# DLRM tower with one-hot table reads: three tables' blocks for tiles 2 to 5 divided in two, and tile 0's transposes placed behind single picks

### What does this kernel compute?

```python
e = jnp.stack([tbl_0[ids[:, 0]], ..., tbl_25[ids[:, 25]]], axis=1)
all_emb = jnp.concatenate([bottom_output[:, None, :], e], axis=1)
gram = jnp.einsum('bfd,bgd->bfg', all_emb, all_emb)
z = gram[:, _TRIU_I, _TRIU_J].reshape(2048, -1)
h = jnp.concatenate([z, r_bottom_output], axis=1)
h = jnp.maximum(h @ W_top1 + b_top1, 0.0)
h = jnp.maximum(h @ W_top2 + b_top2, 0.0)
y = h @ W_top3
```

### Which lines change?

The blocks [2..5] of the hot tables with numbers 2, 3 and 7 become [2, 3] and [4, 5]. The picks of such a table in tile 1's window have two tiles instead of four, and three two-tile picks are added in tile 3's window: 47 picks in place of 44. In the first window a turn stands behind each pick from the second on, where before there was one behind the second, fourth and sixth, and two more at the end.

```diff
-ODD_A, ODD_B = [2, 4, 8, 12], [2, 6, 10]
+ODD_A, ODD_B = [2, 4, 8, 12], [2, 4, 6, 10]
 EVEN_A, EVEN_B = [0, 3, 7, 11, 14], [0, 2, 5, 9, 13]
-STARTS = [ODD_A, ODD_A, ODD_B, ODD_B, EVEN_A, EVEN_A, EVEN_A, [0, 2, 6, 10, 14], EVEN_B, EVEN_B]
+STARTS = [ODD_A, ODD_A, ODD_B, ODD_B, EVEN_A, EVEN_A, EVEN_A, [0, 2, 4, 6, 10, 14], EVEN_B, EVEN_B]
...
             for k, x in enumerate(picks):
-                steps += [x] + (rows[k // 2:k // 2 + 1] if k % 2 == 1 else [])
+                steps += [x] + (rows[k - 1:k] if k > 0 else [])
             first, second = picks_from(2)[:2]
-            return steps + rows[len(picks) // 2:] + [("gram", 0, 0), first, ("gram", 0, 1), second]
+            return steps + rows[len(picks) - 1:] + [("gram", 0, 0), first, ("gram", 0, 1), second]
```

### What does the profiler show before the change?

How to read it: one execution, slowest core, us unless ns; L and a number is a source line. 1 busy time by engine, 2 the same in 40 slices (tenths; PEclk the granted TensorE clock), 3 DMA queues, 4 the chain that set the end, 5 groups by cost and what they waited for, 6 DMA issues and landing times.

```text
span 381.3 us, 12761 instructions
## 1 busy us (share of the span) xinstructions
PE 347.9 (91%) x5800; PEld 299.2 (78%) x5800; DVE 226.5 (59%) x183; ACT 132.4 (35%) x235; POOL 260.8 (68%) x280
## 2 busy tenths in 40 slices
PE   0777799899999999999999999999999989988985
PEld 0766687678788878878888878879888968977875
DVE  4799389999475665769666384657436613610221
ACT  2761453333251515124152424205252515244100
POOL 6777778777777777777777777777777777771000
PEclk9999899999999999999999999999999989999999
DMA  7984224466222631226312352226322632254130
GB/s 190 246 222 119 55 51 108 120 175 152 71 58 65 133 102 51 69 54 135 97 51 71 86 144 59 67 53 130 101 58 71 133 97 55 67 128 105 36 60 1
DMA packets 44602, 36.69 MB, mean 96 GB/s; under 512 B 33325, under 2 KB 38391, under 8 KB 44549
## 3 DMA queue, kind: packets, MB, share of 16 engines
q1 hardware_dynamic: 34169, 17.79, 19.9%
q0 software_dynamic: 8704, 17.84, 18.0%
q10 hardware_dynamic: 1675, 0.26, 0.4%
HBM read 29.67 MB, written 6.20 MB: 94 GB/s over the span
## 4 chain that ended last, share of the span: by engine, by line
PE 79%; DVE 8%; DMA 5%; issue 3%; ACT 2%; SPq 1%; DVEq 0%; ACTq 0%
PE featP L591 17%; PE featP L592 16%; PE workP L624 14%; PE workP L645 11%; PE workP L660 8%; PE featP L607 7%; DVE onehot L435 5%; PE workP L641 4%; DVE hot_lo L450 3%; PE idsP L564 2%; DMA embT<-table 2%; DMA scratch<-gram 1%; DMA w_sb<-table 1%; DMA zT<-scratch 1%; PE workP L673 1%
## 5 line engine op out<-in xcount | busy, mean ns | idle before, releaser
L364 POOL DMA_INDIRECT rows<-table,idx_all x272 | 259.9, 956 | 84.1 <-issue 81.0
L435 DVE TENSOR_TENSOR onehot<-idsP,rowid 125x1536 fp32r<-125x1536 f32 (+4 forms) x115 | 188.2, 1688 | 28.4 <-PE featP L592 27.4
L591 PE MATMUL featP<-onehot,hot_hi 125*128 125x512 f32 (+2 forms) x406 | 145.5, 367 | 14.6 <-DVE hot_lo L450 7.3
L592 PE MATMUL featP<-onehot,hot_lo 125*128 125x512 f32 (+2 forms) x406 | 141.1, 356 | 0.0
L591 PEld LDWEIGHTS featP<-onehot,hot_hi 125*128 125x128 f32 x406 | 78.6, 194 | 25.3 <-DVE hot_lo L450 7.6
L592 PEld LDWEIGHTS featP<-onehot,hot_lo 125*128 125x128 f32 x406 | 78.8, 194 | 7.4
L624 PEld LDWEIGHTS workP<-embT 128*32 128x32 f32 x4096 | 46.9, 109 | 24.3 <-issue 21.5
L624 PE MATMUL workP<-embT 128*32 128x27 f32 x4096 | 57.0, 195 | 8.8 <-issue 2.9
L497 ACT COPY hotT<-featP 128x512 f32<-128x512 f32 (+3 forms) x49 | 22.7, 473 | 95.1 <-PE featP L592 95.1
L645 PE MATMUL workP<-zT,w_sb 126*128 126x256 f32 (+1 forms) x216 | 49.1, 364 | 0.5 <-DMA zT<-scratch 0.4
L521 ACT COPY embT<-hotT 128x512 f32<-128x512 f32 (+1 forms) x44 | 35.7, 876 | 34.5 <-PE workP L624 27.4
(11 more groups left out here) (32 smaller groups left out, 96.1 us busy)
## 6 DMA issues: line engine op xcount, KB each, us to landing
scratch<-gram SPq DMA_DIRECT2D x28, 189.0 KB
rows<-table,idx_all POOLq DMA_INDIRECT x272
zT<-scratch SPq DMA_DIRECT2D x21, 126.0 KB
embT<-table SPq DMA_DIRECT2D x2, 560.0 KB
w_sb<-table SPq DMA_DIRECT2D x2, 560.0 KB
botT<-bottom SPq DMA_DIRECT2D x8, 128.0 KB, 2.4
w_sb<-w SPq DMA_DIRECT2D x1, 1024.0 KB
w_sb<-table SPq DMA_DIRECT2D x2, 448.0 KB
```

The lines of the kernel that those rows point to most:

```text
L364: nc.gpsimd.indirect_dma_start(rows[:, slot, m, :], None, tables[(COLD + HOT)[GROUP * g + m]], bass.IndirectOffsetOnAxis(ap=idx_all[:, k, ...
L435: nc.vector.tensor_tensor(onehot[:, j % 3, 0:hi - lo, 0:cols], idsP[0:HP, p % 2, 0:cols].unsqueeze(1).to_broadcast([HP, hi - lo, cols]), r ...
L591: nc.tensor.matmul(acc, hot_hi[n][:, c, :], columns, start=c == 0, stop=False)
L592: last = nc.tensor.matmul(acc, hot_lo[n][:, c, :], columns, start=False, stop=c == CUT[n] - 1)
```

### How long did it take before?

| | |
|---|---|
| median of 3 runs | 383.84 us (380.0 to 386.48) |
| profiled execution | 383.29 us, span 381.3 us |
| PE busy | 347.9 us (91%) |
| DVE busy | 226.5 us (59%) |
| ACT busy | 132.4 us (35%) |
| POOL busy | 260.8 us (68%), x280 |
| granted TensorE clock | 0.991 mean |

### Did it help?

The edit cost 3.4% of the run time.

The changed kernel takes 395.87 us (median of 4 runs, 395.13 to 396.76); the kernel before takes 384.53 us (median of 4 runs taken beside it). The ratio is 1.0336, 95% interval 1.024 to 1.0433: slower.

A forecast was written before the change was run, and what follows sets the result against it. Only PE's idle time counted as gain, with VectorE busy throughout tile 1's window and PE nearly full in tile 3's. Terms 1.0 + 0.5 + 1.0 - 1.7 gave a 0.8 us gain: 383.0 us, range 379.5 to 386.5.

The forecast's parts named there:

- The first window's end: End of tile 0's window: one ScalarE copy left instead of three, so the first gram starts about 1.0 us earlier.
- The extra 0.5 us for a spared low clock: Behind PE's pause at the end of tile 0's window: a shorter pause may spare part of the lower clock, 0.5 us.
- Tile 1's window: Between 60 and 70 us: halved first pick brings the last hot table about 2.1 us forward; 1.0 of 2.3 us idle regained.
- The price of the added matmuls: 104 two-tile matmuls for 52 four-tile ones (0.5 us), three id spreads (0.4 us), some eight chunk starts (0.1 us each): 1.7 us.
- The way named for the other side: Early turns hold three banks, delaying first-window picks; added picks run at VectorE's pace in tile 3's window: 4 us more, 388 us.

### Why was the prediction wrong?

The prediction was 383.0 us, no real change; measured were 395.87 us, 11.3 us over the kernel before timed beside it. About two thirds of that are side effects outside of what the change computes. Three more picks made the load of the picks' ids 47 rows instead of 44, and this load alone cost 3.6 us when put into the kernel before (387.0 against 383.4 us); with 48 rows in the changed kernel the excess over the kernel before fell from 11.3 to 8.7 us. The 113 more instructions of TensorE (55 matmuls, 55 weight loads, 3 waits) moved every later border between the blocks of 16,384 bytes in which its program is loaded; moved back to where they were, with tiny matmuls in idle time, the excess fell from 8.7 to 3.6 us (387.8 us, ratio 1.0074, 1.0031 to 1.0118). These tiny matmuls move all borders, the early ones too; the profiles show 2.6 us of it in the last stretch. What is left belongs to the split itself, which moved work out of a stretch where it gave back little and into one where TensorE was nearly full.

Point by point:

- **The first window's end (gain of 1.0 us expected): right in size, but not kept.** With 48 rows the first gram started at 41.60 us with the new places of the turns and at 42.77 us with the old ones. At the end both took the same time, 392.1 us. The extra 0.5 us for a spared low clock did not show: the clock of the stretch from 40 to 52 us, with the first gram unit in it, was 0.86 after and 0.86 before.
- **The start (left out of the sum): the step that failed first.** The sum has no term for the work ahead of the first pick, so it took it as unchanged; the prediction did not ask what else has one row for each pick. The load of ids landed near 9.2 us instead of 3.4 us, the first table's data behind it, and the first pick began 4.1 us later. What the trace shows is that the 47 packets start one by one, 0.08 us apart, over 5.4 us, with at most 2 under way at once, and 44 or 48 all within 0.6 us, with 12 and 16 under way. The Trainium skill, in "DMA: Bandwidth & Descriptors", section "Why a DMA increments its semaphore by 16 and not by 1", says that such a copy is split over the largest number of engines up to 16 that divides its outer size, and that 127 partitions thus go over one; by that rule 44 rows use 11, 47 use one and 48 use 16. The numbers of packets under way at once (12, 2 and 16) agree with it, give or take one.
- **Tile 1's window (idle time of 1.0 us taken back): failed.** The last hot table did come earlier, as foreseen: ScalarE began it 22.5 us after the first gram unit instead of 25.0. And the window did shrink: with 47 rows, PE reached tile 1's second gram unit 2.7 us earlier than before in spite of the start. Of this nothing was kept, since PE stopped there for 2.96 us (0.54 us before) and then ran at a lower clock (0.78 from 80 to 82 us and 0.68 from 82 to 86 us, 1.00 before). Both kernels left that unit near 82 us. The next block of PE's instructions began to load only at 78.23 us, behind the tower's weights. With 48 rows and the weights issued after that unit, the pause was gone and tile 2's first gram unit came at 89.2 us instead of 94.6 us (97.6 us in the kernel before).
- **The price of the added matmuls (1.7 us): near, but it was the wrong question.** PE's time from tile 2's second to tile 3's second gram unit grew from 21.0 to 27.9 us, 6.9 us, where the prediction had counted on some 6 us moved in and at most 1.7 us added. But work that is moved is only free if the stretch that it leaves becomes as much shorter. Here the end of that stretch was set by the weights and the instruction block behind them: with 48 rows it took 53.0 us from the first gram unit to tile 2's first, instead of 54.8 us, and 48.1 us with the weights issued late. So of the 6 us, 1.8 were won and all were paid, since PE was nearly full where they went.
- **Tile 4's window (not in the sum): 2.9 us.** It has two parts. Its first gram unit took 3.5 us instead of 1.9, by several stops of 0.1 to 0.5 us inside it for which no semaphore accounts; what causes them stays open. The other 1.2 us is the way of the pair products through `scratch`. VectorE walks through its list in order, and the added one-hots, together with those of the next window, put its copy of tile 3's second gram unit at 135.86 us, 4.1 us after that unit's start (1.9 before). The write to `scratch` follows the copy, and the tower's first layer waited 0.99 us for the way back, where before it did not wait. In the kernels that came there sooner this wait was longer: 2.85 us with 48 rows and the weights late, 2.26 us with 48 rows and the tiny matmuls, and both ran at a clock of 0.50 behind it. That the order of VectorE is the reason is read from the timelines; no run moved the copy alone.
- **The end (not in the sum).** From tile 14's second gram unit on, 40.9 us against 36.9 us, by pauses in which PE waits for no semaphore. With the borders of the blocks moved in the kernel before, 36.9 became 40.5; with them moved back in the changed kernel with 48 rows, 40.0 became 37.4. Over all eight profiles, the three with the borders of the kernel before took 36.9 to 37.4 us and the five with those of the changed kernel 40.0 to 42.4 us. Blocks of 16,384 bytes on the DMA queue named "instruction" are seen in the trace some 46 times. The Trainium skill, in "Runtime: NRT & Kernel Launch", section "Instruction fetch mechanics", says that an engine's program is streamed in blocks of 16 KiB or 256 instructions, and that crossing a border is mostly hidden. The block size agrees with the packets: in the changed kernel 256 of TensorE's instructions go by for each of them, on average. The hiding held for most borders here, but not for some that fall in gram units (stops of 1.45 to 2.96 us in the changed kernel) or in a turn (1.31 us).
- **The way named for the other side** was late picks of the first window, by turns that hold the PSUM banks, and small picks at VectorE's pace in tile 3's window, 388 us. Neither shows: with 48 rows the first gram unit was earlier than before (41.60 against 42.79 us), and with 47 rows PE was busy for over 99% from 90 to 130 us.

Which part of the last 3.6 us is the added matmuls, and which the wait for the products with the low clock behind it, no run separates. In the profile with 48 rows and the tiny matmuls, tile 3's window (7.1 us longer than before) and tile 4's (4.2 us longer) together cost 11.3 us, against 3.7 us that were won ahead of them; some 2 us of that came back in the later windows. The effects of the borders and of the late weights on the whole time rest on medians of runs that spread by up to 7.5 us, the 11.3, 8.7 and 3.6 us come from three sets of runs, each with the kernel before timed beside it, and there is one profile of each kernel.

### What carries over to other kernels?

Before a change that adds one item to a list, look for every tensor whose number of rows is the length of that list: a load of 47 rows landed near 9.2 us where one of 44 or 48 landed near 3.4 us, and held up all that stood behind it. Here a row of zeros more, 48 in all, undid it. Before work is moved out of a stretch, find what sets the end of the stretch: if it is a load, or the instructions that come behind that load, the work's time is not won there (1.8 of some 6 us here), but it is paid where it goes. And a difference of a few microseconds between two long, unrolled programs can be the place of the blocks' borders: some tiny matmuls in idle time, ahead of all, tell it apart (28 of them made the last 37 us of the kernel before 3.7 us longer).

### What was not expected of the hardware?

- A load of 47 rows of 2 KB had its packets start over 5.4 us, at most 2 at once; one of 44 over 0.5 us, 12 at once, and one of 48 over 0.6 us, 16 at once.
- TensorE stood still for up to 3.2 us inside runs of tiny matmuls, with no semaphore to wait for. The stop in tile 1's second gram unit vanished when 1.5 MB of weights were issued later, and a stop in tile 14's second gram unit came 56 matmuls (112 instructions) earlier when the program was shifted by 112 instructions.
- The granted clock fell to 0.78 (80 to 82 us) and 0.68 (82 to 86 us) after 2.96 us of idle time of TensorE, and was 1.00 again from 86 us on. After a wait of 2.85 us for the pair products it was 0.50 from 142 to 145 us, and the steps up to the next gram unit took 6.0 us instead of 3.2.
